# Ranks within experts by five matmuls over shifted blocks, and the relu's bias column copied together with its block

### What is the reference?

```python
def gnn(feat, adj, W, a_1, a_2, a_12, W_1, W_2):
    h = feat @ W
    logits = swap(h @ a_1) + h @ a_2 + (h @ a_12) @ swap(h)
    e = leaky_relu(logits, 0.2)
    e = where(adj > 0, e, -9e15)
    h_prime = softmax(e, axis=-1) @ feat
    return elu(feat @ W_1 + h_prime @ W_2)

def ffn(x, W1, b1, Wg, bg, Wd, bd):
    H = gelu(x @ W1 + b1)
    probs = softmax(H @ Wg + bg)
    assign = argmax(probs)
    # for every expert e: out += where(assign == e, probs[:, e] * (H @ Wd[e] + bd[e]), 0)

x = x + gnn(layernorm(x), adj, ...)
x = x + ffn(layernorm(x), ...)
```

### Which lines change?

The five rank matmuls accumulate into five blocks of eight columns at once: the triangular matrix over all blocks, then the matrix of ones over the blocks shifted by one to four. `hot` gets a fifth block of zeros, so that the fifth block of the result is the group's total. The column `C` of the product is scaled beforehand in the weight and copied together with f2; the function `d_v` is dropped, `d_f2` stands in its place in VectorE's slot, ahead of `d_probs_n` and `d_xlo` instead of behind them, and the relu waits for `f2_ok`.

```diff
-        f2 = sb("f2", [P, RING, TPG, C])
-        vcol = sb("vcol", [P, 2, TPG])
+        f2 = sb("f2", [P, RING, TPG, C + 1])
-        hot = sb("hot", [P, 2, TPG, NE], BF16)
+        hot = sb("hot", [P, 2, TPG + 1, NE], BF16)
-        ps_rank = ps[:, B_SM, 128:128 + TPG * NE].rearrange("p (t e) -> p t e", e=NE)
-        ps_tot = ps[:, B_SM, 192:192 + NE]
+        ps_rank = ps[:, B_SM, 128:128 + (TPG + 1) * NE].rearrange("p (t e) -> p t e", e=NE)
...
+            nc.gpsimd.memset(hot[:], 0.0).then_inc(consts, 1)
...
-                for b in range(TPG):
-                    nc.tensor.matmul(ps_rank[:, b, :], before[:], hot[:, g.two, b, :], start=True, stop=(b == 0))
-                    for a in range(b):
-                        nc.tensor.matmul(ps_rank[:, b, :], ones_bf[:], hot[:, g.two, a, :], start=False,
-                                         stop=(a == b - 1))
-                for b in range(TPG):
-                    m = nc.tensor.matmul(ps_tot, ones_bf[:], hot[:, g.two, b, :], start=(b == 0), stop=(b == TPG - 1))
+                nc.tensor.matmul(ps_rank, before[:], hot[:, g.two], start=True, stop=False)
+                for k in range(1, TPG + 1):
+                    m = nc.tensor.matmul(ps_rank[:, k:TPG + 1, :], ones_bf[:], hot[:, g.two, 0:TPG + 1 - k, :],
+                                         start=False, stop=(k == TPG))
                 m.then_inc(S["rank_ps"], 1)
...
-                after(act, S["vcol_ok"], g)
+                after(act, S["f2_ok"], g)
...
-                                             bias=vcol[:, g.two, b:b + 1], scale=1.0 - SLOPE)
+                                             bias=f2[:, g.ring, b, C:C + 1], scale=1.0 - SLOPE)
...
-                V.tensor_copy(w2v[:, C:C + 1], ps[:, 1, 257:258]).then_inc(setup_dve, 1)
+                V.tensor_scalar(w2v[:, C:C + 1], ps[:, 1, 257:258], 1.0 - SLOPE, None, ALU.mult).then_inc(setup_dve, 1)
...
-            def d_v(t):
-                g = back(t, 2, NG)
-                if g is None:
-                    return
-                after(dve, S["f2_ps"], g)
-                after(dve, S["relu_ok"], g, 2)
-                V.tensor_scalar(vcol[:, g.two, 0:F2_IN], ps_f2[:, :, C], 1.0 - SLOPE, None, ALU.mult)
-                V.tensor_scalar(vcol[:, g.two, F2_IN:TPG], ps_f2b[:, :, C], 1.0 - SLOPE, None,
-                                ALU.mult).then_inc(S["vcol_ok"], 1)
...
-                V.tensor_copy(f2[:, g.ring, 0:F2_IN], ps_f2[:, :, 0:C])
-                V.tensor_copy(f2[:, g.ring, F2_IN:TPG], ps_f2b[:, :, 0:C]).then_inc(S["f2_ok"], 1)
+                V.tensor_copy(f2[:, g.ring, 0:F2_IN], ps_f2)
+                V.tensor_copy(f2[:, g.ring, F2_IN:TPG], ps_f2b).then_inc(S["f2_ok"], 1)
...
-                    V.tensor_tensor(hot[:, g.two], hit[:, g.two], wide(hmx[:, g.two]),
+                    V.tensor_tensor(hot[:, g.two, 0:TPG], hit[:, g.two], wide(hmx[:, g.two]),
...
                 d_probs(t)
-                d_v(t)
+                d_f2(t)
                 d_probs_n(t)
                 d_xlo(t)
...
-                d_f2(t)
                 d_stats2(t)
```

More of the change, by code:

```diff
@@ L220, in build @@
         adj_in = [sem(f"adj_in{i}") for i in range(2)]
-        names = ["stats", "var_eps", "rstd_ok", "fn_ok", "fT_ps", "fT_ok", "g_ps", "gT_ok", "f2_ps", "f2_ok", "vcol_ok",
+        names = ["stats", "var_eps", "rstd_ok", "fn_ok", "fT_ps", "fT_ok", "g_ps", "gT_ok", "f2_ps", "f2_ok",
                  "lg_ps", "relu_ok", "mask_ok", "leaky_ok", "nmax_ok", "probs", "rsum_ok", "probs_n", "pT_ps", "pT_ok",
@@ L298, in load_weights @@
                 if n == 1:
-                    sp.wait_ge(consts, 23)
+                    sp.wait_ge(consts, 24)
                     for dst, src in ((w1g[:], g_w1), (w1f[:], f_w1), (b1f[:], f_b1.rearrange("(h p) -> p h", p=P)),
@@ L367, in _ @@
             nc.gpsimd.memset(wg[:], 0.0).then_inc(consts, 1)
-            pool.wait_ge(consts, 13)
+            nc.gpsimd.memset(hot[:], 0.0).then_inc(consts, 1)
+            pool.wait_ge(consts, 14)
             nc.gpsimd.affine_select(out=far[:], in_=far[:], compare_op=ALU.not_equal, fill=NEG / SLOPE, base=0,
@@ L383, in _ @@
             nc.gpsimd.tensor_copy(tok[:], tok_i[:]).then_inc(consts, 1)
-            pool.wait_ge(consts, 23)
+            pool.wait_ge(consts, 24)
             pool.dma_start(rows[NE * REGION:NE * REGION + P, :], padrow[:]).then_inc(pad0_sent, 16)
@@ L469, in _ @@
             nc.tensor.transpose(ps[:, 0, P:2 * P], a12_sb[:], ident[:]).then_inc(setup_pe, 1)
-            pe.wait_ge(consts, 23)
+            pe.wait_ge(consts, 24)
             pe.wait_ge(setup_dve, 2)
@@ L552, in t_hout @@
                     nc.tensor.matmul(bank(B_H)[:, b, :], fT[:, g.ring, b * P:(b + 1) * P], w1g[:], start=True, stop=False)
-                    m = nc.tensor.matmul(bank(B_H)[:, b, :], pT[:, g.two, b * P:(b + 1) * P], f2[:, g.ring, b, :],
+                    m = nc.tensor.matmul(bank(B_H)[:, b, :], pT[:, g.two, b * P:(b + 1) * P], f2[:, g.ring, b, 0:C],
                                          start=False, stop=True)
@@ L1111, in d_route @@
                     after(dve, S["carried"], g, 1)
-                    V.tensor_tensor(pos[:, g.two], ps_rank, carry[:].unsqueeze(1).to_broadcast([P, TPG, NE]),
+                    V.tensor_tensor(pos[:, g.two], ps_rank[:, 0:TPG, :], carry[:].unsqueeze(1).to_broadcast([P, TPG, NE]),
                                     ALU.add).then_inc(S["pos_ok"], 1)
@@ L1115, in d_route @@
                     after(dve, S["pos_ok"], g)
-                    V.tensor_tensor(carry[:], ps_tot, carry[:], ALU.add).then_inc(S["carried"], 1)
-                    V.tensor_tensor(pos2[:, g.two], pos[:, g.two], hot[:, g.two], ALU.mult).then_inc(S["pos_hot"], 1)
+                    V.tensor_tensor(carry[:], ps_rank[:, TPG, :], carry[:], ALU.add).then_inc(S["carried"], 1)
+                    V.tensor_tensor(pos2[:, g.two], pos[:, g.two], hot[:, g.two, 0:TPG], ALU.mult).then_inc(S["pos_hot"], 1)
                 if k == 2:
```

### What does the profiler show before the change?

The page is one execution under the profiler, slowest core; times in us unless marked ns, Lnnn a source line. Parts: engine busy times, 40 slices in busy tenths (PEclk is TensorE's granted clock), DMA queues, the critical chain, the costliest instruction groups (busy, mean ns, idle before and its releaser), DMA issues.

```text
span 761.0 us, 18090 instructions
## 1 busy us (share of the span) xinstructions
PE 666.4 (88%) x4594; PEld 513.9 (68%) x4595; DVE 485.0 (64%) x2043; ACT 470.2 (62%) x972; POOL 451.2 (59%) x692
## 2 busy tenths in 40 slices
PE   3799899889888988988898643999999999999995
PEld 2577777667666766766676432777777777777774
DVE  4799999788988888897888583333433333333331
ACT  1589899789788887987888632444334434444340
POOL 4145677877777777877776561255455455455445
PEclk9999999999999999999999865999999999999998
DMA  4511212121211212121110013122222222222210
GB/s 129 153 57 44 75 54 79 50 71 57 63 62 45 77 45 76 49 73 52 60 39 23 22 51 75 33 70 69 58 64 72 60 61 69 60 60 69 64 46 28
DMA packets 66164, 46.82 MB, mean 62 GB/s; under 512 B 9131, under 2 KB 60843, under 8 KB 66121
## 3 DMA queue, kind: packets, MB, share of 16 engines
q1 hardware_dynamic: 56488, 28.64, 14.2%
q0 software_dynamic: 8480, 17.13, 7.0%
q10 hardware_dynamic: 1152, 0.54, 0.3%
HBM read 28.62 MB, written 18.17 MB: 61 GB/s over the span
## 4 chain that ended last, share of the span: by engine, by line
PE 40%; POOL 21%; issue 21%; DVE 9%; ACT 1%; POOLq 1%; DMA 1%; SPq 0%; DVEq 0%; ACTq 0%
PE ps L700 18%; POOL rows L428 12%; PE ps L573 5%; PE ps L574 5%; PE ps L575 5%; POOL rowb L395 3%; PE ps L697 3%; DVE fn L939 2%; PE ps L665 2%; DVE xn L1041 2%; POOL rstd L395 2%; POOL ve L393 2%; POOL spare L248 1%; DVE pr L1001 1%; POOL out L455 1%
## 5 line engine op out<-in xcount | busy, mean ns | idle before, releaser
L852 ACT ACTIVATE hT<-ps,b1f 128x512 f32<-128x512 f32 x136 | 93.4, 687 | 131.2 <-PE ps L575 128.3
L455 POOL DMA_INDIRECT out<-xb,desti x136 | 132.5, 974 | 50.4 <-issue 50.4
L428 POOL DMA_INDIRECT rows<-rowb,desti x128 | 133.7, 1044 | 43.4 <-issue 35.8
L700 PE MATMUL ps<-wd,hT 128*128 x1088 | 157.5, 288 | 0.0
L700 PEld LDWEIGHTS ps<-wd,hT 128*128 128x128 f32 x1088 | 131.6, 191 | 9.0
L573 PE MATMUL ps<-xT_hi,w_hi 128*128 128x512 f32 x264 | 124.5, 472 | 5.2 <-ACT xT_hi L792 2.9
L574 PE MATMUL ps<-xT_hi,w_lo 128*128 128x512 f32 x264 | 107.7, 408 | 0.0
L575 PE MATMUL ps<-xT_lo,w_hi 128*128 128x512 f32 x264 | 106.8, 405 | 0.0
L1236 DVE SCALAR_TENSOR_TENSOR xb<-ps,rowb 128x128 f32<-128x128 f32 x136 | 38.3, 345 | 86.2 <-PE ps L700 86.2
L1224 DVE TENSOR_TENSOR xT_lo<-ps,xT_hi 128x512 fp32r<-128x512 f32 x34 | 23.5, 692 | 100.6 <-PE ps L575 70.5
L405 POOL TENSOR_TENSOR rowb<-ex,rr 128x512 f32<-128x512 f32 x32 | 45.8, 1430 | 69.2 <-DVE ex L1014 40.6
(11 more groups left out here) (159 smaller groups left out, 1482.9 us busy)
## 6 DMA issues: line engine op xcount, KB each, us to landing
rowb<-rows SPq DMA_DIRECT2D x132, 66.0 KB
xb<-x SPq DMA_DIRECT2D x32, 256.0 KB, 2.9
adjb<-adj SPq DMA_DIRECT2D x32, 256.0 KB, 3.2
out<-xb,desti POOLq DMA_INDIRECT x136, 2.3
rows<-rowb,desti POOLq DMA_INDIRECT x128, 2.4
rows<-padrow ACTq DMA_DIRECT2D x4, 66.0 KB, 2.1
rows<-padrow SPq DMA_DIRECT2D x4, 66.0 KB, 2.0
rowb<-rows ACTq DMA_DIRECT2D x4, 66.0 KB
```

What stands on the lines that cost most here:

```text
L428: nc.gpsimd.indirect_dma_start(rows[:, :], bass.IndirectOffsetOnAxis(desti[:, g.ring, b:b + 1], 0), rowb[:, g.ring, b, :], None, bounds_ch ...
L455: nc.gpsimd.indirect_dma_start(out_rows[:, :], bass.IndirectOffsetOnAxis(ctok[:, q.ring, b:b + 1], 0), cout[:, q.ring, b, :], None, bounds ...
L700: m = nc.tensor.matmul(bank(B_Y + q.two)[:, b, :], chT[:, q.two, h, b * P:(b + 1) * P], wd[:, bass.ds(w * (NCH * C) + h * C, C)], start=False,
L852: nc.scalar.activation(chT[:, q.two, h, :], ps[:, B_HID + h % 2, :], ACT.Gelu, bias=b1f[:, h:h + 1]).then_inc(C_["hid"], 1)
```

### How fast was the old version?

| | us |
|---|---|
| median of three runs | 759.55 |
| profiled execution: its own time, its span | 761.0, 761.0 |
| TensorE (PE) busy | 666.4 (88%) |
| VectorE (DVE) busy | 485.0 (64%) |
| ScalarE (ACT) busy | 470.2 (62%) |
| GpSimd (POOL) busy | 451.2 (59%) |

### What happened to the run time?

The kernel needs nearly the same time, 0.38% more.

The changed kernel takes 763.09 us, median of 16 runs (761.14 to 764.39); the kernel before, beside it, 760.12 us (758.99 to 761.3). The ratio is 1.0038 with a 95% interval of 1.0030 to 1.0046: 3.0 us slower, 0.6 us above the forecast range.

The account below looks back on a forecast made before the run. Two rings through VectorE were taken to pace the graph stage. 0.2 us saved in the drain and some tenths in slots, against a delayed pr in others, made no change that can be told: 759.0 us, range 754.5 to 762.5.

Parts of the forecast that it names:

- a delayed pr in slots without GpSimd's addition: Graph stage, slots where pr used to begin first: the copies ahead delay pr; no size given, set against the gains.
- a few tenths gained: Graph stage: some tenths of a us saved in slots that nobody holds, besides 0.2 us in the drain.
- a slot with the addition: Graph stage: pr stands until GpSimd's addition is done, the copies fit into that stretch, pr still ends near 248.0 us.
- The 0.2 us of the shorter ranks: TensorE, graph stage: rank matmuls take about 0.2 us instead of 0.42; the 0.2 us saved counts about once, in the drain.
- a ring: Graph stage: two rings through VectorE set the pace, the second from pr through TensorE to the gate; slot about 13 us.
- nine or ten slots in which TensorE sets the pace: Graph stage: VectorE waits for TensorE's gate transposes in 9 slots, 9.5 us; the slower case counts ten such slots.
- The later relu: ScalarE, graph stage: the relu starts about 0.6 us later, absorbed because ScalarE stood 0.73 us before pT.
- The way to slower that was named: Graph stage: GpSimd's addition holds the copies too, pr ends 0.6 us later in ten slots, about 764 us; slower 0.22.

### Why was the prediction wrong?

The forecast was no change (759.0 us, 754.5 to 762.5); the change cost 3.0 us (763.09 against 760.12 us, ratio 1.0038). **The main cause is two side effects of the f2 part, and neither is in what it computes:** f2's new size moved the tiles of the second stage, and the copies of f2, now ahead of pr, cost time while the pipeline fills. With both undone (the tiles back in their old place, the f2 blocks copied behind pr again in the first twelve slots) and the rest of the change kept, the kernel took 1.0001 times the time of before (0.9988 to 1.0014).

- **The step that failed: the copies ahead of pr were priced from the loop, and they cost where the loop isn't running yet.** The forecast's sum named a delayed pr in slots without GpSimd's addition, but gave it no size and let it cancel against a few tenths gained. What it said of a slot with the addition held. There pr (the scaling of the probabilities by rsum, which TensorE then transposes) has to stand until the addition is done, so copies ahead of it cost nothing: pr still ends 1.82 us after the addition's start, and seven slots of the loop take 91.26 us after and 91.29 us before. The Trainium skill, "SBUF — State Buffer", section "SBUF: two separate sides", describes the port pair that VectorE and GpSimd share as an exclusive lock; the trace agrees, with pr at 0.69 us alone and 1.76 us behind an addition of 1.26 us. But ahead of the loop stand twelve peeled slots, written out one by one, in which the pipeline fills. In the first slot with a pr there is no addition to hide behind, and TensorE gets pr 0.52 us later (1.48 us instead of 0.96 us after rsum). Undoing the order in the peeled slots and nowhere else left 1.0001, undoing it everywhere but there left 1.0019 (1.0006 to 1.0033), 0.8 us more at the same granted clock: the loss lies in the filling. The traces put 0.4 to 0.55 us of it into that first slot; yet undoing the order in that slot alone left 1.0014 (1.0002 to 1.0025). This overlaps with 1.0001, and whether later peeled slots add to the loss was not settled.
- **The other step that failed: the second stage had no term in the sum.** f2's extra column and the dropped bias tile shift the tiles that the second stage's matmuls stream by 32 bytes, and TensorE, which sets the pace there, needs 8.247 instead of 8.220 us a slot: 0.85 us over 32 slots. Shown alone: 32 unused bytes in the kernel before gave the same 8.247 us and a ratio of 1.0013 (1.0001 to 1.0025), and another 32 bytes in the changed kernel gave 8.193 us. The Trainium skill, "SBUF — State Buffer", section "Operand start alignment", asks only that an operand start at a multiple of its element size, and says of itself that it is about legality, not speed. All three places keep that rule, and they differ in speed.
- **The 0.2 us of the shorter ranks did not reach the end.** The step that they would count about once, in the drain, failed: the last send follows the last `hot` by 10.14 us instead of 9.89 us, because VectorE, a little sooner at its table operations, holds up both of GpSimd's small operations instead of one. Alone, the rank part took 1.0005 times the time of before (0.9990 to 1.0020): no change that these runs tell.
- **Waits read as a ring were partly the clock.** The forecast counted nine or ten slots in which TensorE sets the pace (VectorE waits for its gate transposes, 9.5 us in nine slots), and drew its rows from one of 13.96 us. That slot (241.83 to 255.79 us) holds a fall of the granted clock, 0.83 from 245 to 255 us. The four longest of the nine waits, 6.8 of 9.5 us, end in stretches with such a fall. The seven slots behind it, at the full clock, take 13.04 us each and hold one such wait, of 0.4 us; the chain that ends last there runs through GpSimd's sends.
- **The later relu cost nothing that these runs tell, as forecast.** At the same granted clock, moving the copies alone cost 0.8 us with the relu as before, and the whole f2 part 1.7 us, of which 0.85 us are the moved tiles.
- **The way to slower that was named** (the copies themselves held by the addition, 0.6 us in each of ten slots, put at 764 us where this sum makes 765) came near the time by another road: the copies took 0.52 and 0.27 us beside the addition, as long as before.
- **What stays open.** 0.85 us from the place and 0.4 to 0.9 us from the filling make 1.3 to 1.8 us of 3.0. Much of the rest seems to lie in the runs of before that stood beside the changed kernel: their median is 760.12 us, and three other sets of runs of before, on three chips, have 760.59, 761.05 and 761.30 us. At the same granted clock the changed kernel's 16 runs lie 1.6 to 2.1 us above these three sets. The runs with 760.12 us have no clock on record, so whether the clock or the chip made them faster was not settled. Also open is whether five matmuls instead of fourteen lower the clock a little: of the variants timed, the five with five matmuls had a mean granted clock (full speed is 1) 0.0009 to 0.0029 below that of before, the three with fourteen between 0.0016 below and 0.0008 above it, and 0.001 goes with 0.29 us.

### What carries over to other kernels?

A transfer that is free in a pipeline's loop is to be priced a second time in the slots that fill and drain it, where the operation that hid it isn't running yet. A tile that changes its size moves every tile declared behind it: compare the pace of stages that the change doesn't touch, slot by slot, and put a grown tile last (or pad it) before judging the change. When two spans differ by less than their clock falls, compare stretches with the same granted clock, and not the spans.

### What did the runs show of the hardware?

- The byte at which tiles begin changes the 128x512 matmuls that stream them by a few ns: with xT_hi and the tiles around it 64 bytes behind their old place, at it, and 32 bytes behind it, a second-stage slot with twelve such matmuls took 8.193, 8.220 and 8.247 us, and the three kinds of matmul 477, 395 and 390 ns, 480, 397 and 391 ns, and 483, 397 and 396 ns. No run tells which of the shifted tiles does it, or by what rule.
- The granted clock falls to half now and then even in a stage in which TensorE is busy for 88% of the time (229.89 of 260 us), at other moments in each trace, and a slot that holds a fall was 0.9 us longer (13.96 against 13.04 us). Runs of one kernel spread over 2 to 5 us.
- A VectorE operation on a tile of one partition holds up GpSimd too: a GpSimd cast that took 0.21 us ahead of it took 1.37 us beside it, while VectorE worked on 1,088 elements of one partition (1.28 us).
- VectorE copies from PSUM ran beside GpSimd's addition at their usual length (0.52 and 0.27 us, against 0.54 and 0.28 us), while an operation with two SBUF inputs waited for it (1.76 us against 0.69 us), and the addition waited for that operation where it began first (1.78 us against 1.27 us).
